# Layer 0 without a stage ahead of it: the input is normalised inside its projection, and most of the modulation is made at the last border

## The chip, the cores and the metric

The program runs on all 8 cores of one Trainium2 chip. Each core computes the four layers for all 4096 tokens and then its own share of what follows. The metric is the device time of the slowest core in microseconds (us). The engines are named PE (matrix products and transposes, with PEld for its weight loads), DVE (vector), ACT (activation functions), POOL (GpSimd) and SP (which issues the transfers).

## The reference, cut to what matters

```python
x = L0_attn_x                                        # (1, 4096, 256)
mod = (_silu(L0_c) @ L0_wmod).reshape(L0_c.shape[0], 6, 1, -1)
sa, ca, ga, sb, cb, gb = (mod[:, 0], ...)            # shift, scale, gate, twice
ga = (2 * (ga >= 0) - 1) * jnp.maximum(jnp.abs(ga), 0.25)   # gb likewise
h = _layernorm(x, axis=-1) * (1 + ca) + sa
x = x + ga * _L0_attn_ref(h, ...)                    # four layers, see below
h = _layernorm(x, axis=-1) * (1 + cb) + sb
x = x + gb * _L0_ffn_ref(h, ...)                     # 8 experts
mod = (_silu(L1_c) @ L1_wmod).reshape(L1_c.shape[0], 6, 1, -1)
...                                                  # second block, same shape

def _L0_attn_ref(x, Wq, bq, ...):
    for i in range(4):
        residual = x
        q, k, v = x @ Wq[i] + bq[i], x @ Wk[i] + bk[i], x @ Wv[i] + bv[i]
        Q, K = jax.nn.elu(q) + 1.0, jax.nn.elu(k) + 1.0
        KV, Ksum = (K * v).sum over tokens, K.sum over tokens
        V = Q * KV / (Q * Ksum + 1e-06)
        a = gelu(gelu(V @ Wo[i] + bo[i]))
        x = _ln(a + residual, ...)
        x = _ln(gelu(gelu(x @ W1[i] + b1[i]) @ W2[i] + b2[i]) + x, ...)
```

The sums over all tokens (`KV`, `Ksum`) stand between the projection of a layer and everything else in it. The change touches the making of `mod` and of the first `h`.

## The kernel before

Each product is made of three 32-bit products (`products`, L118): weight high part by data high part, weight low part by data high part, weight high part by data low part. So each weight and each tile of data is first rounded (the high part, `whi`, `x_h`) and then subtracted from itself (the low part, `wlo`, `x_l`).

The first stage is `setup` (L234). SP loads `prm`, the eight tiles of 512 tokens of x and the two modulation matrices `wmod`. PE multiplies all 24 columns' worth of modulation (two blocks of 12; a column is one 128x1 output, in two products over the 256 inputs). DVE measures each tile (`bn_stats`, `bn_aggr`), POOL takes the power -1/2 of the variance (`deviation`, L231), DVE subtracts and scales into `xn`, PE transposes to channels (L143), and ACT adds shift and scale while it copies to `xcur`. ACT and POOL also split the attention weights of layer 0 (`stage_a` to `whi`, `wlo`). A barrier of all engines ends the stage.

`layers` (L376) follows. A layer begins with its projection: NL = 9 units of 256, 384, 384 and six times 512 tokens. For a unit u, PE computes the products k, v and q (`product_of`); ACT makes the two halves of elu (`keys`, `queries`); DVE adds up (`key_sum`, `value_sum`, `query`), then rounds the tile of unit u+2 (`high`); POOL makes its low part (L588). In layers 0 to 2 the products of the units 6 to 8 stand in the order k6, k7, k8, v6, q6, v7, v8 behind those of unit 5, and q7, q8 come later. PE's results rotate over three pairs of PSUM banks, so the product of one kind waits until the earlier one in its banks is read. The other weights of a layer come in 8 parts (`part_of_rest`); ACT rounds each (L715) and POOL subtracts (L578).

Between projection and the rest of the layer is the border (`prologue`): DVE has the token sums, makes the values of the first tile, and PE goes on with the product by Wo. Where PE would idle there, `keep_busy` (L147) gives it transposes whose results nobody reads. In layers 0 to 2 late q products stand there too; layer 3 has none left, so its border, the last one, holds 30 + 9 + 20 + 9 such transposes.

The order on each engine is the order in which the code of its block is written; semaphores alone tie the engines together. SP too works its list in order, so a load that waits holds back those behind it.

Of the kernel before, what the change touches and what calls it, by code (L numbers as in the profile page):

```python
# [233 lines left out]
def setup(nc, m, io):  # L234

    with ExitStack() as ctx:
        sem = semaphores(nc, ctx)
        sb = lambda n, s, dt=F32: ctx.enter_context(nc.sbuf_tensor(n, s, dt))
        R_X, R_N = 4, 2
        PARTS_1 = 6  # L240
        xt = sb("xt", [P, R_X, NB, D])
        xn = sb("xn", [P, R_N, NB, D])
        stats, mv = (m.stats_a, m.stats_b), (m.mv_a, m.mv_b)
        veps, rstd = (m.veps_a, m.veps_b), (m.rstd_a, m.rstd_b)
        sc = sb("sc", [P, 2 * KC])
        sgn, mag = sb("sgn", [P, 4, KC]), sb("mag", [P, 4, KC])
        wm = m.wide[:].rearrange("p c n -> p (c n)")[:, 0:2 * KC * 6 * D].rearrange("p (l k n) -> p l k n", l=2, k=KC)
        prm_in, wmod_in, x_in = sem("prm_in"), [sem("wmod_in0"), sem("wmod_in1")], [sem("x_in%d" % r) for r in range(R_X)]
        s = named(sem, "su_", "ident_z whi_s silu_s mod_mm mod_cp mod_a mod_b mod_s st ag var rs nm back evac")
        block = ctx.enter_context(nc.Block())  # L250

        @block.sync
        def _(sp):
            x_rows = io["x"].rearrange("(t b p) d -> t p b d", b=NB, p=P)
            sp.dma_start(m.prm[:], io["prm"]).then_inc(prm_in, 16)
            sp.dma_start(xt[:, 0], x_rows[0]).then_inc(x_in[0], 16)
            sp.dma_start(wm[:, 0], io["wmod"][0]).then_inc(wmod_in[0], 16)
            for t in range(1, R_X):
                sp.dma_start(xt[:, t], x_rows[t]).then_inc(x_in[t], 16)
            sp.dma_start(wm[:, 1], io["wmod"][1]).then_inc(wmod_in[1], 16)  # L260
            for t in range(R_X, NT):

                sp.wait_ge(s["nm"], t - R_X + 1)
                sp.dma_start(xt[:, t % R_X], x_rows[t]).then_inc(x_in[t % R_X], 16)
                if t == R_X:
                    sp.dma_start(m.stage_a[:], io["wl0"][0, :, 0:W_O]).then_inc(m.stage_a_in, 16)

        @block.gpsimd
        def _(pool):
            pool.memset(m.minus_half[:], -0.5)  # L270
            pool.memset(m.ident[:], 0.0).then_inc(s["ident_z"], 1)
            pool.wait_ge(s["ident_z"], 1)
            pool.affine_select(out=m.ident[:], in_=m.ident[:], compare_op=ALU.not_equal, fill=1.0, base=0,
                               pattern=[[-1, P]], channel_multiplier=1).then_inc(m.constants, 1)
            pool.wait_ge(m.constants, 1)
            for t in range(NT):
                pool.wait_ge(s["var"], t + 1)

                wait(pool, s["nm"], t - 1)
                deviation(pool, m, rstd[t % 2], veps[t % 2], T).then_inc(s["rs"], 1)  # L280

            pool.wait_ge(s["whi_s"], 1)
            pool.tensor_tensor(m.wlo[:, 0:W_O], m.stage_a[:], m.whi[:, 0:W_O].bitcast(F32), ALU.subtract)

        @block.scalar
        def _(act):
            act.wait_ge(prm_in, 16)
            act.activation(sc[:], m.prm[:, COL_C:COL_C + 2 * KC], ACT.Silu).then_inc(s["silu_s"], 1)
            act.wait_ge(s["mod_s"], 1)
            for t in range(NT):  # L290
                act.wait_ge(s["back"], t + 1)
                for c in range(KC):
                    e = act.activation(m.xcur[:, c, t * T:(t + 1) * T], m.ps[:, 4 + 2 * (t % 2) + c, :], ACT.Identity,
                                       bias=m.mod(0, "sa", c), scale=m.mod(0, "ca", c))
                e.then_inc(s["evac"], 1)
                if t == NT - 3:

                    act.wait_ge(m.stage_a_in, 16)
                    act.activation(m.whi[:, 0:W_O], m.stage_a[:], ACT.Identity).then_inc(s["whi_s"], 1)

        @block.tensor
        def _(pe):
            def modulation(l, columns):
                for j in columns:
                    for k in range(KC):
                        mm = pe.matmul(m.ps[:, l, j:j + 1], wm[:, l, k, j * P:(j + 1) * P], sc[:, l * KC + k:l * KC + k + 1],
                                       start=k == 0, stop=k == KC - 1)
                mm.then_inc(s["mod_mm"], 1)

            pe.wait_ge(s["silu_s"], 1)  # L310
            pe.wait_ge(wmod_in[0], 16)
            modulation(0, range(6 * KC))
            pe.wait_ge(m.constants, 1)
            for t in range(NT):
                pe.wait_ge(s["nm"], t + 1)
# [3 lines left out]
                if 1 <= t <= PARTS_1:  # L319

                    if t == 1:
                        pe.wait_ge(wmod_in[1], 16)
# [2272 lines left out]
```

## Time and profile before

| | |
|---|---|
| median of 3 runs | 1464.7 us (1464.63 to 1466.09) |
| the profiled execution | 1466.5 us |
| its span, slowest core (3) | 1465.0 us |
| the other cores' spans | 1453.5 to 1464.6 us |
| busy PE, DVE, ACT, POOL | 1361.2, 931.0, 923.0, 712.1 us |

The span is the time from the first to the last instruction of one core; what lies around it is 1.5 us. Times of instructions are read from core 3. L12 is line 12 of the kernel before. "PEclk" is the clock that PE was granted, as a share of full speed (1.00 is 2.4 GHz, 0.50 is 1.2 GHz).

### The profile page before, as it was taken

How to read it: one execution, taken by the hardware profiler on the slowest of the kernel's cores; microseconds unless marked ns; L12 is line 12 of the kernel's file. 1: busy time of each engine (PE TensorE's matmuls, PEld its weight loads, DVE VectorE, ACT ScalarE, POOL GpSimd, SP SyncE). 2: the span in 40 equal slices, each digit the busy share in tenths (PEclk: the TensorE clock that was granted, in tenths of full speed). 3: DMA queues.
4: the chain of work that ended last, by engine and by line, in shares of the span. 5: the costliest groups of instructions: out<-in, count | busy, mean ns of one | idle time of the engine just before them, and what ended most of it. 6: DMA issues, size and time to landing. Idle time of an engine off the chain costs nothing. (4 is left out here: it accounts for less than half of the span.)

```text
span 1465.0 us, 23839 instructions; the slowest of 8 cores (1453.5 to 1465.0 us)
## 1 busy us (share of the span) xinstructions
PE 1361.2 (93%) x7302; PEld 1173.2 (80%) x7302; DVE 931.0 (64%) x1789; ACT 923.0 (63%) x1530; POOL 712.1 (49%) x555
## 2 busy tenths in 40 slices
PE   5899999999998999999999999999988899998897
PEld 5887888887878988888878888878776887777796
DVE  5568777863677778834686878635743666757431
ACT  1696676665986686576876766657645776647221
POOL 2443565556444655546535565565535584314411
PEclk9699999999999999999999999999998999999799
DMA  7110000000110000000100000000120534230000
GB/s 224 52 54 19 1 1 1 1 1 1 51 37 1 1 1 1 1 0 9 62 19 1 1 1 1 1 1 22 52 98 1 151 116 98 76 115 5 1 1 15
DMA packets 16082, 47.59 MB, mean 32 GB/s; under 512 B 1220, under 2 KB 7244, under 8 KB 13144
## 3 DMA queue, kind: packets, MB, share of 16 engines
q1 hardware_dynamic: 15960, 46.07, 10.3%
q8 instruction: 63, 1.03, 0.3%
q14 instruction: 59, 0.48, 0.1%
HBM read 45.52 MB, written 0.55 MB: 31 GB/s over the span
## 5 line engine op out<-in xcount | busy, mean ns | idle before, releaser
L633 POOL TENSOR_TENSOR h_l<-hf,h_h 128x512 fp32r<-128x512 f32 (+3 forms) x232 | 273.5, 1193 | 150.4 <-ACT h_h L790 150.4
L787 ACT ACTIVATE hf<-ps,prm 128x512 f32<-128x512 f32 (+3 forms) x232 | 148.3, 639 | 223.0 <-PE ps L932 120.7
L926 PE MATMUL ps<-x_h,whi 128*128 128x512 f32 (+3 forms) x464 | 178.3, 387 | 12.1 <-ACT h_h L790 8.1
L960 PE MATMUL ps<-h_h,whi 128*128 128x512 f32 (+3 forms) x464 | 170.9, 371 | 0.0
L961 PE MATMUL ps<-h_h,wlo 128*128 128x512 f32 (+3 forms) x464 | 169.9, 369 | 0.0
L927 PE MATMUL ps<-x_h,wlo 128*128 128x512 f32 (+3 forms) x464 | 169.8, 369 | 0.0
L1128 DVE RECIPROCAL V<-V 128x512 f32<-128x512 f32 (+3 forms) x50 | 150.4, 3013 | 7.0 <-POOL V L606 2.6
L790 ACT ACTIVATE h_h<-ps,prm 128x512 fp32r<-128x512 f32 (+3 forms) x232 | 147.2, 634 | 0.0
L964 PE MATMUL ps<-h_l,whi 128*128 128x512 f32 (+3 forms) x464 | 133.8, 369 | 4.5 <-POOL h_l L633 4.5
L932 PE MATMUL ps<-x_l,whi 128*128 128x512 f32 (+3 forms) x464 | 128.9, 369 | 0.9 <-DVE x_l L1161 0.8
L122 PE MATMUL ps<-x_h,whi 128*128 128x512 f32 (+4 forms) x316 | 116.1, 370 | 5.2 <-DVE x_h L1008 3.0
L123 PE MATMUL ps<-x_h,wlo 128*128 128x512 f32 (+4 forms) x316 | 114.9, 366 | 0.0
L231 POOL TENSOR_TENSOR rstd_b<-veps_b,minus_half 128x4 f32<-128x4 f32 (+2 forms) x38 | 53.4, 1405 | 122.2 <-DVE veps_b L219 89.4
L926 PEld LDWEIGHTS ps<-x_h,whi 128*128 128x128 f32 x464 | 88.2, 190 | 29.2 <-issue 18.3
L612 POOL TENSOR_TENSOR v_l<-V,v_h 128x512 fp32r<-128x512 f32 (+3 forms) x50 | 64.2, 1288 | 77.1 <-ACT v_h L739 77.1
L964 PEld LDWEIGHTS ps<-h_l,whi 128*128 128x128 f32 x464 | 84.9, 189 | 18.8 <-issue 5.3
L960 PEld LDWEIGHTS ps<-h_h,whi 128*128 128x128 f32 x464 | 87.5, 188 | 13.5
L961 PEld LDWEIGHTS ps<-h_h,wlo 128*128 128x128 f32 x464 | 87.6, 189 | 13.1
L927 PEld LDWEIGHTS ps<-x_h,wlo 128*128 128x128 f32 x464 | 88.3, 190 | 10.7
L932 PEld LDWEIGHTS ps<-x_l,whi 128*128 128x128 f32 x464 | 84.1, 188 | 15.6 <-issue 2.3
L127 PE MATMUL ps<-x_l,whi 128*128 128x512 f32 (+4 forms) x316 | 90.3, 367 | 1.4 <-POOL x_l L588 1.4
L588 POOL TENSOR_TENSOR x_l<-xcur,x_h 128x1024 fp32r<-128x1024 f32 (+4 forms) x28 | 60.9, 2182 | 54.6 <-DVE x_h L1008 54.6
(360 smaller groups left out, 3411.3 us busy)
## 6 DMA issues: line engine op xcount, KB each, us to landing
xcur<-in_wmoe SPq DMA_DIRECT2D x9, 1024.0 KB, 6.2
stage_b<-in_wl SPq DMA_DIRECT2D x16, 320.0 KB, 2.9
wide<-in_wmoe SPq DMA_DIRECT2D x5, 1024.0 KB, 5.5
xt<-in_x SPq DMA_DIRECT2D x8, 512.0 KB, 8.8
stage_b<-in_wl SPq DMA_DIRECT2D x16, 256.0 KB, 2.7
xcur<-in_wf SPq DMA_DIRECT2D x4, 1024.0 KB, 8.1
wide<-in_wmod SPq DMA_DIRECT2D x2, 1536.0 KB, 14.0
stage_a<-in_wl SPq DMA_DIRECT2D x4, 768.0 KB, 6.1
```

The lines of the kernel that those rows point to most:

```text
L122: pe.matmul(out, wh, mh, start=start and i == 0, stop=False)
L123: pe.matmul(out, wl, mh, start=False, stop=False)
L633: pool.tensor_tensor(h_l[:, n % R_HH, 0:w], hf[:, n % R_HF, 0:w], h_h[:, n % R_HH, 0:w].bitcast(F32), ALU.subtract).then_inc(s["h_l_s"], 1)
L787: act.activation(hf[:, n % R_HF, 0:w], ps[:, n % R_BANK, 0:w], ACT.Gelu_apprx_tanh, bias=vec(L, "b1", n))
L790: act.activation(h_h[:, n % R_HH, 0:w], ps[:, n % R_BANK, 0:w], ACT.Gelu_apprx_tanh, bias=vec(L, "b1", n)).then_inc(s["h_s"], 1)
L926: pe.matmul(ps[:, n % R_BANK, 0:w], wh, x_h[:, r, k, 0:w], start=k == 0, stop=False)
L927: pe.matmul(ps[:, n % R_BANK, 0:w], wl, x_h[:, r, k, 0:w], start=False, stop=False)
L932: mm = pe.matmul(ps[:, n % R_BANK, 0:w], wpair(W_1, k, FF, n)[0], x_l[:, r, k, 0:w], start=False, stop=k == KC - 1)
L960: pe.matmul(ps[:, 2 + c, 0:w], wh, h_h[:, n % R_HH, 0:w], start=n == 0, stop=False)
L961: pe.matmul(ps[:, 2 + c, 0:w], wl, h_h[:, n % R_HH, 0:w], start=False, stop=False)
L964: mm = pe.matmul(ps[:, 2 + c, 0:w], weight(whi, W_2, n, D, c), h_l[:, n % R_HH, 0:w], start=False, stop=n == FC - 1)
L1128: dve.reciprocal(out, out).then_inc(s["rec_s"], 1)
```

## The change

`setup` is gone, with its barrier. At the start of `layers` each engine gets a `bring_in`: the shift and scale columns of block 0 are made (4 columns of 24), the first three tiles of x are measured, and the first two are brought in (transposed and written to `xcur`), while the weights for k, v and q are split in three pieces by themselves. PE opens with 40 transposes of `keep_busy`. The other tiles are brought in during the units 0 to 5 of layer 0, in the tiles of the units (256, 384, 384, 512 ...): `BROUGHT_IN` says in which unit PE transposes and ACT writes a tile, DVE rounds it and POOL makes its low part, and `NORMED_IN`, one unit earlier, when DVE measures and normalises it. The room for x is three buffers that layer 0 doesn't use yet (`R_X` = 3), so a load waits until the tile three before it is normalised. In layer 0 POOL rounds the 8 parts of the other weights itself; ACT doesn't. The other 20 columns of modulation are made at the border of layer 3 in the place of all its `keep_busy` transposes (6, 3, 5 and 4 columns, and 2 behind the first products of the following turn), with `wmod` loaded before, and DVE finishes them there (`some_columns`, `other_columns`). The loads for the stage of the experts now also wait for the last of these columns.

```diff
-def setup(nc, m, io):
...
+        BROUGHT_IN = {0: (2,), 1: (3,), 2: (4,), 3: (5, 6), 4: (7,), 5: (8,)}
+        NORMED_IN = {0: (3,), 1: (4,), 2: (5, 6), 3: (7,), 4: (8,)}
+        HEAD_COLUMNS = 2 * KC
+        MOD_STEPS = (6, 3, 5, 4, 2)
...
         @block.sync
+            sp.dma_start(m.prm[:], io["prm"]).then_inc(prm_in, 16)
+            rows(0)
+            sp.dma_start(wm_head, io["wmod"][0][:, :, 0:HEAD_COLUMNS * P]).then_inc(wm_in, 16)
+            first_weights(W_K)
+            rows(1)
+            first_weights(W_V)
+            first_weights(W_Q)
+            rows(2)
+            part(0, 0)
+            rows(3)
...
             sp.wait_ge(s["tot_s"], LAYERS)
+            sp.wait_ge(s["mod_mm"], 1 + len(MOD_STEPS))
...
         @block.gpsimd
+                if L == 0:
+                    pool.wait_ge(stage_b_in[t % SLOTS], 16 * (t // SLOTS + 1))
+                    pool.tensor_scalar(whi[:, at:at + n], src, 1.0, None, ALU.mult).then_inc(s["high_s"], 1)
...
+                if L == 0:
+                    for v in BROUGHT_IN.get(u, ()):
+                        low(L, v)
+                    for v in NORMED_IN.get(u, ()):
+                        norm_in(v)
...
         @block.scalar
+            def bring_in():
+                act.wait_ge(prm_in, 16)
+                act.activation(sc[:], m.prm[:, COL_C:COL_C + 2 * KC], ACT.Silu).then_inc(s["silu_s"], 1)
+                first_high(W_K)
+                act.wait_ge(s["mod_s"], 1)
+                evac_in(0)
+                first_high(W_V)
+                first_high(W_Q)
+                evac_in(1)
...
                 keys(L, u)
+                if L == 0:
+                    for v in BROUGHT_IN.get(u, ())[:1]:
+                        evac_in(v)
                 if u in beside(L):
                     queries(L, u)
+                if L == 0:
+                    for v in BROUGHT_IN.get(u, ())[1:]:
+                        evac_in(v)
...
         @block.tensor
+            def channels_in(t):
+                pe.wait_ge(s["in_nm"], t + 1)
+                if t >= 2:
+                    pe.wait_ge(s["in_evac"], t)
+                to_channels(pe, ps, in_bank(t), xn[t % R_N], TILES[t][1], ident).then_inc(s["in_back"], 1)
+
+            def bring_in():
+                pe.wait_ge(m.constants, 1)
+                keep_busy(pe, ps, 6, ident, 40)
+                pe.wait_ge(s["silu_s"], 1)
+                pe.wait_ge(wm_in, 16)
+                modulation([(0, j) for j in range(HEAD_COLUMNS)], 3)
+                channels_in(0)
+                channels_in(1)
...
         @block.vector
+            def bring_in():
+                measure_in(0)
+                norm_in(0)
+                measure_in(1)
+                head_columns()
+                norm_in(1)
+                high(0, 0)
+                measure_in(2)
+                high(0, 1)
+                norm_in(2)
...
             def project(L, u):
+                if L == 0:
+                    key_sum(L, u)
+                    value_sum(L, u)
+                    for v in BROUGHT_IN[u]:
+                        high(L, v)
+                    for v in NORMED_IN.get(u, ()):
+                        measure_in(v)
+                    query(L, u)
+                    for v in NORMED_IN.get(u, ()):
+                        norm_in(v)
+                    return
```

The first place is the start of PE's program, up to the first product of layer 0. Before, it is the 24 columns (L306) and the transposes of all tiles; this is one piece of the difference.

```order
-L301 UNCONDITIONAL_BRANCH
-L306 MATMUL ps<-sc,wide 128x1 x24
-L143 MATMUL ps<-ident,xn 128x128 x16
-L306 MATMUL ps<-sc,wide 128x1 x4
...
 L821 UNCONDITIONAL_BRANCH
+L150 MATMUL ps<-ident 128x128 x40
+L827 MATMUL ps<-sc,wide 128x1 x8
+L143 MATMUL ps<-ident,ga 128x128 x4
+L143 MATMUL ps<-ident,f 128x128 x6
 L122 MATMUL ps<-x_h,whi 128x256
```

Ahead of the first product now stand 8 one-column products and 10 transposes; the other 54 transposes moved into the units.

The second place is DVE in a unit of 512 tokens, unit 4, of layer 0. L1030 and L1040 are the sums of keys and values, L1048 and L1055 the query, L1008 the rounding. Before:

```order
L1030 SCALAR_TENSOR_TENSOR neg,acc<-ps,neg 128x512 x2
L1040 SCALAR_TENSOR_TENSOR neg,acc<-ps,prm,neg 128x512 x2
L1048 TENSOR_SCALAR neg<-neg 128x1024
L1055 SCALAR_TENSOR_TENSOR wide<-neg,wide 128x2x512
L1008 CAST h_h<-xcur 128x1024
L1008 CAST x_h<-xcur 128x1024
```

And after, the same unit:

```order
L1152 SCALAR_TENSOR_TENSOR neg,acc<-ps,neg 128x512 x2
L1162 SCALAR_TENSOR_TENSOR neg,acc<-ps,prm,neg 128x512 x2
L1130 CAST h_h<-xcur 128x1024
L1086 BN_STATS stats_a<-V 128x6 x4
L1090 BN_AGGR mv_a<-stats_a 128x2 x4
L1093 TENSOR_SCALAR veps_a<-mv_a 128x4
L1170 TENSOR_SCALAR neg<-neg 128x1024
L1177 SCALAR_TENSOR_TENSOR wide<-neg,wide 128x2x512
L1101 TENSOR_SCALAR ga<-V,mv_a,rstd_a 128x256 x4
```

The measuring stands between the sums and the query, and the normalising (L1101) behind the query, last in the unit.

The third place is PE at the last border, from the end of the projection to the product by W1. L881, L882 and L886 are the product by Wo, L136 and L143 transposes of data. Before, with the rows of L881 and L882 that repeat left out:

```order
L150 MATMUL ps<-ident 128x128 x30
...
L886 MATMUL ps<-v_l,whi 128x320 x4
L150 MATMUL ps<-ident 128x128 x9
L136 MATMUL ps<-ident,ga 128x128 x4
L136 MATMUL ps<-ident,ga 64x128 x2
L150 MATMUL ps<-ident 128x128 x20
L143 MATMUL ps<-ident,ga 128x128 x4
L143 MATMUL ps<-ident,ga 128x64 x2
L150 MATMUL ps<-ident 128x128 x9
L926 MATMUL ps<-x_h,whi 128x320
```

After:

```order
L827 MATMUL ps<-sc,wide 128x1 x12
...
L927 MATMUL ps<-v_l,whi 128x320 x4
L827 MATMUL ps<-sc,wide 128x1 x6
L136 MATMUL ps<-ident,ga 128x128 x4
L136 MATMUL ps<-ident,ga 64x128 x2
L827 MATMUL ps<-sc,wide 128x1 x10
L143 MATMUL ps<-ident,ga 128x128 x4
L143 MATMUL ps<-ident,ga 128x64 x2
L827 MATMUL ps<-sc,wide 128x1 x8
L974 MATMUL ps<-x_h,whi 128x320
```

Every filling transpose gave its place to one-column products; the order of the rest is the same.

## Rows read from the trace of the kernel before

**Rows 1.** The page: busy time of the engines.

```profile
PE 1361.2 (93%) x7302; PEld 1173.2 (80%) x7302; DVE 931.0 (64%) x1789; ACT 923.0 (63%) x1530; POOL 712.1 (49%) x555
```

**Rows 2.** Windows: length, busy of PE, PEld, DVE, ACT, POOL, PEclk, DMA share, GB/s.

```profile
0.00:51.40 51.40, 32.37 (x160) 31.73 (x161) 29.31 (x118) 14.43 (x19) 14.26 (x18) 0.81 0.53 160
51.40:97.90 46.50, 45.67 (x216) 39.99 (x217) 26.47 (x63) 37.90 (x63) 23.83 (x14) 0.92 0.25 76
97.90:121.60 23.70, 22.65 (x98) 17.95 (x97) 18.37 (x37) 19.64 (x31) 10.49 (x10) 1.00 0.15 43
```

**Rows 3.** Timeline of PE: start, us, instruction, idle before it.

```profile
13.81 10.37 PE L306 MATMUL ps<-sc,wide 128*128 128x1 f32 x48 [13.81 <-DMA wide<-in_wmod]
...
51.41 0.55 PE L122 MATMUL ps<-x_h,whi 128*128 128x256 f32 x1 [2.97 <-DVE x_h L1008]
...
117.12 0.63 PE L127 MATMUL ps<-x_l,whi 128*128 128x512 f32 x2
```

**Rows 4.** Timeline of DVE, the first two tiles of x.

```profile
8.67 1.41 DVE L348 BATCH_NORM_STATS2 stats_a<-xt 128x6 f32<-128x256 f32 x4 [8.67 <-DMA xt<-in_x]
...
15.21 1.41 DVE L348 BATCH_NORM_STATS2 stats_b<-xt 128x6 f32<-128x256 f32 x4 [4.37 <-DMA xt<-in_x]
```

**Rows 5.** Transfers from 0 to 80 us, in 2 us slices.

```profile
GB/s 0 81 201 320 336 259 341 329 286 258 269 346 268 240 47 257 28 237 12 5 0 0 0 0 0 0 224 287 145 0 126 22 0 0 131 4 0 46 85 0
```

**Rows 6.** Timeline from 35 to 40 us: one tile of the first stage.

```profile
35.93 1.40 DVE L348 BATCH_NORM_STATS2 stats_a<-xt 128x6 f32<-128x256 f32 x4
...
36.26 1.94 PE L143 MATMUL ps<-ident,xn 128*128 128x128 f32 x8
...
38.09 1.38 DVE L363 TENSOR_SCALAR xn<-xt,mv_b,rstd_b 128x256 f32<-128x256 f32 x4
38.29 1.22 POOL L231 TENSOR_TENSOR rstd_a<-veps_a,minus_half 128x4 f32<-128x4 f32 x1 [2.24 <-DVE veps_a L355]
38.30 1.45 ACT L293 ACTIVATE xcur<-ps,modc 128x512 f32<-128x512 f32 x2 [2.01 <-PE ps L143]
```

**Rows 7.** Timeline of DVE in units 0 and 3 of layer 0.

```profile
57.73 0.42 DVE L1030 SCALAR_TENSOR_TENSOR neg<-ps,neg 128x256 f32<-128x256 f32 x1 [5.92 <-ACT neg L685]
...
78.91 0.69 DVE L1030 SCALAR_TENSOR_TENSOR neg<-ps,neg 128x512 f32<-128x512 f32 x1 [1.84 <-ACT neg L685]
...
83.46 0.69 DVE L1048 TENSOR_SCALAR neg<-neg 128x1024 f32<-128x1024 f32 x1 [1.63 <-ACT neg L685]
84.62 1.23 DVE L1055 SCALAR_TENSOR_TENSOR wide<-neg,wide 128x1024 f32<-128x1024 f32 x1 [0.47 <-ACT wide L700]
85.76 0.69 DVE L1008 CAST x_h<-xcur 128x1024 fp32r<-128x1024 f32 x1
```

**Rows 8.** Timeline of DVE and POOL where they overlap.

```profile
100.44 2.85 POOL L588 TENSOR_TENSOR x_l<-xcur,x_h 128x1024 fp32r<-128x1024 f32 x1
...
101.36 3.01 DVE L1055 SCALAR_TENSOR_TENSOR wide<-neg,wide 128x1024 f32<-128x1024 f32 x1 [0.33 <-ACT wide L700]
```

**Rows 9.** Timeline of PE at the last border.

```profile
1057.84 0.39 PE L881 MATMUL ps<-v_h,whi 128*128 128x320 f32 x1 [2.43 <-ACT v_h L739]
...
1063.73 2.35 PE L150 MATMUL ps<-ident 128*128 128x128 f32 x20
1068.45 0.89 PE L143 MATMUL ps<-ident,ga 128*128 128x128 f32 x6 [2.38 <-DVE ga L224]
1069.28 2.18 PE L150 MATMUL ps<-ident 128*128 128x128 f32 x9
...
1074.75 0.39 PE L926 MATMUL ps<-x_h,whi 128*128 128x320 f32 x1 [0.95 <-ACT h_h L790]
```

**Rows 10.** Windows at the last border, columns as in rows 2.

```profile
1070.00:1072.00 2.00, 2.00 (x10) 2.00 (x9) 2.00 (x3) 1.59 (x4) 0.00 (x0) 0.50 0.93 393
```

**Rows 11.** Timeline of SP, the loads behind the last border.

```profile
1054.13 0.38 SPq L564 DMA_DIRECT2D wide<-in_xT  x1
...
1137.56 0.33 SPq L1342 DMA_DIRECT2D wide<-in_wmoe  x1
```

More of the change, by code:

```diff
@@ L551, in _, with rows @@
         def _(sp):
[L552 to L557 removed]
+            def rows(t):
+                a, w = TILES[t]
+                wait(sp, s["in_nm"], t - R_X + 1)
+                sp.dma_start(xt[t % R_X][:, 0:w // P], io["x"][a:a + w].rearrange("(b p) d -> p b d", p=P)).then_inc(x_in[t % R_X], 16)
@@ new lines, in _ @@
+            sp.dma_start(m.prm[:], io["prm"]).then_inc(prm_in, 16)
[8 more added lines that the diff above has]
+            rows(3)
+            part(0, 1)
+            rows(4)
+            part(0, 2)
+            part(0, 3)
+            rows(5)
+            rows(6)
@@ new lines, in _ @@
+            part(0, 4)
+            rows(7)
+            part(0, 5)
+            rows(8)
+            part(0, 6)
+            part(0, 7)
+            next_weights(0)
+            for L in range(1, LAYERS):
+                for t in range(PARTS):
+                    part(L, t)
+                    if L == LAYERS - 1 and t == SLOTS - 1:
+                        sp.wait_ge(s["v_s"], KC * g_of(L, 0))
+                        sp.dma_start(wm_rest, io["wmod"][0][:, :, HEAD_COLUMNS * P:]).then_inc(wm_late, 16)
+                        sp.dma_start(wm_last, io["wmod"][1]).then_inc(wm_late, 16)
@@ L822, in _, with modulation, mod_step @@
         def _(pe):
+            def modulation(columns, bank):
+                for l, j in columns:
+                    for k in range(KC):
+                        w, n = (wm_last, j) if l else ((wm_rest, j - HEAD_COLUMNS) if j >= HEAD_COLUMNS else (wm_head, j))
+                        mm = pe.matmul(ps[:, bank, 6 * KC * l + j:6 * KC * l + j + 1], w[:, k, n * P:(n + 1) * P], sc[:, l * KC + k:l * KC + k + 1],
+                                       start=k == 0, stop=k == KC - 1)
+                mm.then_inc(s["mod_mm"], 1)
+            def mod_step(i):
+                if i == 0:
+                    pe.wait_ge(wm_late, 32)
+                at = sum(MOD_STEPS[:i])
+                modulation(COLUMNS[at:at + MOD_STEPS[i]], MOD_BANKS[i > 0])
+            def channels_in(t):
[11 more added lines that the diff above has]
+                channels_in(1)
             def tokens_b(L, t):
@@ L1078, in project @@
                     high(L, END)
-                if L and u == 0:
+                if u == 0:
                     measure_b(L - 1, END)
@@ L2522, in build_program @@
         m = shared(nc, ctx)
-        setup(nc, m, io)
         layers(nc, m, io)
```

307 lines of the change are left out of this document (163 added, 144 removed).

## The prediction

> **What bounds the kernel now.** I read the busy times first: PE works 93% of the span [rows 1], so time is won only where PE stands idle, or by taking work from it. The windows by stage show where [rows 2]: the first stage ends at 51.4 us, and PE is busy 32.4 us of it, much of that with one-column products and transposes; the units 0 to 5 of layer 0 then fill 46.5 us with PE busy 45.7; products 7 in number follow up to 117.6 us, and at 121.6 the border is passed. The timeline of PE gives the marks [rows 3]: first product of layer 0 at 51.41, and the last two matmuls of the product v8 from 117.12, at 2.8/12 us each (below), so v8 ends at 117.6. From there the border goes its way (value sums, quotient, product by Wo), the same before and after. So the front of the kernel is judged by one number, the end of v8. From 97.9 the 7 products take 19.7 us, 2.8 us each of 12 matmuls for 512 tokens, in proportion 2.1 for 384 and 1.4 for 256.
>
> **First term: when does the first product start?** Before, 51.4. After, it waits for tile 1 of x to be transposed, which stands ahead of it on PE. In the first stage DVE waited for tile 0 until 8.67 and for tile 1 until 15.21 [rows 4]. Summed from the transfer rates [rows 5], 1.4 MB had been moved at 8.67, though only 0.6 MB were asked for up to and with tile 0 (`prm` 83 KB and 512 KB); at 15.21, 3.5 MB for 2.6. So a load is seen about 0.85 MB, some 2.5 us, after its own bytes. In the new order tile 0 ends at 0.34 MB, the modulation columns at 0.85, the k weights at 1.1, tile 1 at 1.5, the v and q weights at 1.75 and 2.0, tile 2 at 2.4. With the same rates they are seen at 8.0, 9.5, 10.3, 11.8, 12.6, 13.3 and 14.5 us.
> From tile 1 on: measuring 512 tokens takes from 35.93 to 38.09, 2.16 us [rows 6]; 384 take 1.6, so 13.4. POOL's power is 1.2, so 14.7. Normalising 384 at 1.38 per 512 is 1.0, and with a hop 15.9. Six transposes at 1.94/8 us each at the slow clock [rows 6] make 17.2. The columns are not late: the 8 products in the order are 16 records (the first 24 in the program were 48 records of 0.216 us [rows 3]), 3.5 us behind 40 transposes that end near 10.3; with four transposes of tile 0 that is 14.7, and ACT writes tile 0 until 15.6. What is late is the low part of tile 0: POOL's subtraction of the v weights stands ahead of it, and the first product stalls about 0.9 us inside. First product 17.2 us: **34.2 us earlier**. Bounds: 15.5 if the 40 transposes bring the full clock and the loads come as fast as the bytes, 19.5 if both go badly.
>
> **Second term: how long do the units take?** Work moves into them. PE gets 54 transposes, at the full clock 2.35/20 us each [rows 9], 6.3 us; from 17.2 PE alone would then need 0.9 + 46.5 + 6.3 + 19.7 and end v8 at 90.6. ACT is busy 37.9 in the units [rows 2]; it loses the rounding of six parts (0.7 each) and gains seven tiles of 1.45 or less: 43, covered. POOL is busy 23.8 [rows 2]; it gains seven powers (8.5) and the rounding of six parts, which no row shows: below by nothing, above by the two-operand work of POOL in the row where it was longest, 2.85 x 640/1024 = 1.8 each [rows 8]. Even that makes 43 in all, so POOL's length is covered. DVE is busy 26.5 and gains 3.54 (2.16 + 1.38) for each of six tiles of 512 and 2.7 for one of 384: 50.4 of work without its waits. It has no room left beside PE, and its order decides: normalising stands last in the unit, and PE's transposes of that tile stand between v and q of the next. So PE waits for the end of DVE's unit.
> I follow that loop. The first key sum came 6.3 us after the first product (57.73 [rows 7]), table load of ACT included; with the late low part inside, 23.0 now, as the q weights are ready. Unit 0: ACT writes tile 2 only behind PE's q0, until 27.6; rounding, measuring tile 3, query (ACT's exponential and positive part come after the writing) and normalising end at 32.8. A further 512 unit on DVE is: key and value sums 2.8, rounding 0.6, measuring 2.2, query 0.7 + 1.2 [rows 7], normalising 1.4, so 8.9; with 384 sums 8.3; with two tiles in a unit 3.5 more. Ends of normalising: tile 4 at 41.1; tiles 5 and 6 in unit 2 at 51.5 and 52.9; tile 7 in unit 3 at 65.6, because DVE's rounding of tile 6 waits 3 us for ACT, which writes that tile behind its queries; tile 8 in unit 4 at 74.8. PE transposes it and does q5 until 78.6, and 7 products later v8 ends at **98.2**. That is 19.4 us before 117.6.
> Two prices this leaves out. The query waits for ACT's positive part, which comes 0.3 to 0.4 after my time in each of four units: 1.5 us. And DVE meets POOL: plus-one took 1.23 at 84.62 [rows 7], but 3.01 at 101.36, begun while POOL's instruction ran from 100.44 to 103.29; it ended 1.1 after that one [rows 8], so it waited for it. POOL now works more, and just behind DVE's rounding. Nothing bounds the price but the rows: 0 to 1.8 us a unit. I take 0.8 in five units, nearer the small end, since one meeting of this size among six units is what the 26.5 busy us of DVE had before: 4 us (0 to 9).
> On this the Trainium skill has a rule ("SBUF — State Buffer", section "SBUF: two separate sides"): DVE's two-port or two-input instructions and POOL's share one port pair as an exclusive lock, and the loser stands still for the whole instruction. By it each of the measuring's last step, minus-one and plus-one can lose up to one POOL instruction, 1.2 to 2.9 us by the rows, which would give the 9 us and a gain of 6 instead of 11.
>
> **Third term: the last border.** 68 transposes go and 40 one-column products in the program, 80 in the trace, come: 24, 12, 20, 16 and 8. At 0.216 us each, as in the first stage, or 0.12, half of it rounded up, the first 24 take 5.2 or 2.9; the 30 transposes before them took 3.5 at 0.117 and PE then still waited 2.4 for ACT, which covers both [rows 9]. The 12 take 2.6 or 1.4; 9 transposes stood there. The 20 take 4.3 or 2.4, where 20 transposes took 2.35 and PE then waited 2.4. The 16 take 3.5 or 1.9, where 9 took 2.18: only these are on the path, up to 1.4. The 8 behind the first products take 1.7 or 1.0 where PE waited 0.95 for ACT: up to 0.8. The granted clock was 0.50 here even with the transposes [rows 10]. One-column products ran at 0.216 for 10.4 us on end in the first stage [rows 3], so PE will more likely come out of the border at the slow pace: 1 us more. Sum **3 us lost** (0 to 6). Without the wait that covers them the first 24 would cost up to 1.7. The loads of the next stage, issued from 1054.13, now go out some 20 us later; about 5 MB at the 0.3 MB per us of [rows 5] take 17, so they are in by 1095, and SP's next load, of the experts' own stage, was issued at 1137.56 [rows 11]. DVE's new small work comes while it waits for ACT. Layers 1 and 2 have no row changed but the semaphore counts: nothing.
>
> **Sum.** Gain at v8 19.4 - 1.5 - 4 = 13.9, less 3: 10.9. The profiled execution, 1466.5 (span 1465.0 and 1.5 around), would go to 1455.6; it lies 1.8 above the median, so against 1464.7: **1454 us**.
>
> **Rivals.** (a) DVE's order doesn't bind, since its waits are filled and PE runs on: v8 ends at 90.6, gain 27, less 3: 1441 us. For it: the sums over the units, DVE 50.4 and PE 52.8. Against it: PE needs each tile at a fixed place and DVE delivers last in its unit. Between (a) and mine lie mild versions, 1442 to 1448.
> (b) The units stretch more: locks 9 us, and PE, which now idles 1 to 4 us per unit, is granted half clock for spells; the border did this before [rows 9, 10]. Six us more: 1460 us.
> (c) Slower: half clock through most of the projection. Eight transposes took 1.94 at half and would take 0.94 at full [rows 6, 9], so work at half costs double. The gain is eaten when v8 comes at 114.6 or later (117.6 less the 3 lost at the border); PE alone is at 90.6, so from 24 us of full-speed work done at half. With 30 us of it v8 ends at 120.6, and the kernel takes 1471 us. For it: the first stage, with its waits, was at a PEclk of 0.81 on the mean. Against it: the units before were at 0.92 [rows 2], the slow part being their start.
> (d) The change does nothing: excluded, the first product can't need 51 us when its data are there at 15.
> The Trainium skill's "TensorE: Matmul & The Clock Gate" (section "HAM oscillation — how this bites in real kernels") says that idle gaps on PE bring its clock down to half; that is the mechanism of (b) and (c).
>
> **How the numbers follow.** My case (1449 to 1458): 0.5. (a) with its mild versions: 0.25. (b): 0.18. (c): 0.04. The rest, 0.03, is what I don't see. The range 1443 to 1461 leaves out the far end of (a), (c) and part of (b). A measurement of this kernel tells 0.2%, 3 us, from no change. Slower by more: (c) and part of the rest, 0.05; within: the far end of (b), 0.04; faster 0.91.
>
> **What would show it.** First product at 17 (15.5 to 19.5). PE idle before L143 in the units 1 to 4, released by DVE's L1101; DVE waiting once for ACT in unit 3; DVE's L1170 and L1177 with means above 0.69 and 1.23. v8 ended at 98 to 105. At the last border the one-column products at 0.216 and 1 to 5 us more from the end of the projection to the second W1 product. It is wrong if PE shows no such idle time (a), or if PEclk in the windows of layer 0 is well under 1.00 (b, c).

## The result: slower, by 1.1%, with the profile after

| | before | changed |
|---|---|---|
| median, runs on one chip | 1465.2 us (4 runs) | 1481.7 us (4 runs, 1478.2 to 1484.9) |
| ratio | | 1.0111, interval [1.0086, 1.0136] |
| the profiled execution's span | 1465.0 us, core 3 | 1481.3 us, core 0 |

I had said 1454 us, range 1443 to 1461. The kernel is slower than before. (Left out of every comparison and count are runs in which the cores of a whole die, or of both, had a much lower mean clock, down to 0.80; they came with the kernel before and with its variants alike.) In the changed kernel L1101 is the normalising on DVE, L1130 the rounding of a tile (`high`), L1170 and L1177 minus-one and plus-one of the query, L514 and L516 POOL's rounding and subtraction of the weights, L630 ACT's writing of a tile into `xcur`, L827 the one-column products.

The cores of the changed kernel, span and mean granted clock:

```profile
core 0: 1481.3 us, clock 0.946
core 1: 1481.0 us, clock 0.950
core 2: 1466.6 us, clock 0.969
core 3: 1464.4 us, clock 0.974
core 4: 1473.7 us, clock 0.954
core 5: 1478.3 us, clock 0.952
core 6: 1468.8 us, clock 0.957
core 7: 1479.9 us, clock 0.948
```

They fall into two kinds. Cores 2 and 3 have a mean clock of 0.97 and end at 1466.6 and 1464.4; the other six have 0.946 to 0.957. So there are two losses to find, and I read the first on core 3. (Its span hides that loss: it entered the experts' stage at 1146.1 us, in the kernel before at 1139.8, but needed 318.2 us for the rest instead of 325.2. That rest takes 316 to 325 us on the cores of either kernel.) The page's busy times, of core 0, answer to [rows 1]:

```profile
PE 1374.6 (93%) x7274; PEld 1183.6 (80%) x7274; DVE 943.1 (64%) x1787; ACT 919.9 (62%) x1526; POOL 725.7 (49%) x567
```

PE is 13.4 us busier than before, though it has 28 records fewer. Windows of core 3 (columns as in [rows 2]): layer 0 from the first product to the product by Wo, the stretch from there to the product by Wo of layer 1, and two pieces of the units.

```profile
16.20:122.80 106.60, 81.90 (x368) 69.18 (x366) 77.08 (x184) 64.13 (x102) 57.37 (x40) 0.87 0.19 61
122.80:438.40 315.60, 303.93 (x1582) 259.15 (x1582) 218.72 (x398) 221.91 (x366) 167.69 (x131) 1.00 0.04 11
60.00:70.00 10.00, 7.92 (x32) 6.84 (x33) 6.46 (x15) 3.51 (x5) 2.08 (x2) 0.66 0.23 79
80.00:90.00 10.00, 8.03 (x27) 6.73 (x28) 7.40 (x20) 3.35 (x5) 4.90 (x3) 0.60 0.30 105
```

From the first product to Wo took 106.6 us; before, 51.4 to 121.6, so 70.2. The stretch behind it, up to the product by Wo of layer 1, is 315.6, as before (121.6 to 436.7, 315.1). The whole loss of the front lies in the units: PE was busy 81.9 of 106.6 us, at a mean clock of 0.87. The timeline of PE, core 3, for the front:

```profile
1.94 6.56 PE L150 MATMUL ps<-ident 128*128 128x128 f32 x40 [1.94 <-POOL ident L503]
...
14.99 1.51 PE L143 MATMUL ps<-ident,f 128*128 128x128 f32 x6 [4.32 <-DVE f L1101]
16.16 0.56 PE L122 MATMUL ps<-x_h,whi 128*128 128x256 f32 x1
```

The 40 transposes, then the six of tile 1, then the first product at 16.2 (17.1 on core 0). I had said 17.2. The 35 us are there, and by Wo, at 122.8, they are gone: 1.2 us later than before. The last matmuls of v8, by which I had judged the front, end at 119.0 (before: 117.6):

```profile
118.40 0.63 PE L127 MATMUL ps<-x_l,whi 128*128 128x512 f32 x2
```

Where do they go? Units 1 and 2 on core 3, all engines:

```profile
41.22 1.15 POOL L231 TENSOR_TENSOR rstd_a<-veps_a,minus_half 128x4 f32<-128x4 f32 x1 [0.23 <-DVE veps_a L1093]
...
42.36 1.94 POOL L514 TENSOR_SCALAR whi<-stage_b 128x640 fp32r<-128x640 f32 x1
42.54 3.58 DVE L1101 TENSOR_SCALAR ga<-x,mv_a,rstd_a 128x256 f32<-128x256 f32 x4
44.44 1.53 POOL L516 TENSOR_TENSOR wlo<-stage_b,whi 128x640 fp32r<-128x640 f32 x1
...
46.38 1.36 PE L143 MATMUL ps<-ident,ga 128*128 128x128 f32 x8 [4.67 <-DVE ga L1101]
...
47.40 0.67 PE L122 MATMUL ps<-x_h,whi 128*128 128x384 f32 x1
...
47.84 1.45 ACT L630 ACTIVATE xcur<-ps,modc 128x512 f32<-128x512 f32 x2 [5.11 <-PE ps L143]
...
51.29 0.69 DVE L1130 CAST x_h<-xcur 128x1024 fp32r<-128x1024 f32 x1 [2.87 <-PE ps L127]
```

The last of the four normalising instructions, alone:

```profile
44.36 1.76 DVE L1101 TENSOR_SCALAR ga<-x,mv_a,rstd_a 128x256 f32<-128x256 f32 x1
```

Read it as a ring. POOL's power ends at 42.37, and POOL at once begins to round a part of the weights (1.94), then subtracts (1.53, until 45.97). DVE begins normalising tile 4 at 42.54 and needs 3.58 us for what took 1.38 in [rows 6]. Of its four instructions, 0.40 each elsewhere, the three beside the rounding took 0.80, 0.40 and 0.85; the last, beside the subtraction, took 1.76 and ended 0.15 behind it. PE has waited 4.67 us for it and transposes; the q product of this unit stands behind those transposes and starts at 47.40. ACT writes the tile, and DVE's rounding (L1130, at 51.29) has waited 2.87 us more, not for ACT but for that q product, since it writes into the buffer that the product reads. Behind the rounding stand measuring, query and the next normalising, for which PE waits again. The waits of core 3 from 17 to 122 us (us in total, times, longest) add it up:

```profile
PE ps L143 <- DVE f L1101: 16.5, 3, 7.1
PE ps L143 <- DVE ga L1101: 6.0, 2, 4.7
...
DVE x_h L1130 <- PE ps L127: 8.4, 3, 2.9
DVE h_h L1130 <- ACT xcur L630: 4.7, 2, 3.7
DVE neg L1170 <- ACT neg L676: 4.3, 2, 2.5
```

Then the second kind of loss. Windows of core 0, the one from 100 to 240 us, and one at the last border:

```profile
100.00:240.00 140.00, 135.86 (x679) 122.92 (x679) 96.51 (x160) 93.39 (x161) 66.60 (x63) 0.81 0.03 8
1073.00:1100.00 27.00, 25.85 (x113) 25.16 (x114) 14.73 (x24) 8.88 (x18) 7.52 (x9) 0.53 0.13 44
```

The granted clock is 0.81 for 140 us, and it is 0.81 in every shorter window inside as well. So it is a level of its own, and not a mean of the levels 0.50 and 1.00, as the 0.81 of the first stage in [rows 2] is. The profiled execution of before has no such level. On cores 0 and 1 it lasts from 93 to 255 us, on cores 4 to 7 from 43 to 204 with the half clock in between. On core 0, Wo of layer 0 to Wo of layer 1 takes 325.9 us instead of 315.6 on core 3; on cores 4 to 7 it takes 320.

The last border, on core 3, answers to [rows 9]:

```profile
1054.48 2.75 PE L827 MATMUL ps<-sc,wide 128*128 128x1 f32 x24
1060.31 0.61 PE L922 MATMUL ps<-v_h,whi 128*128 128x320 f32 x1 [3.08 <-ACT v_h L738]
...
1067.06 3.78 PE L827 MATMUL ps<-sc,wide 128*128 128x1 f32 x20
1071.79 1.49 PE L143 MATMUL ps<-ident,ga 128*128 128x128 f32 x6 [0.95 <-DVE ga L224]
1073.21 3.57 PE L827 MATMUL ps<-sc,wide 128*128 128x1 f32 x16
```

The first 24 one-column products take 2.75 at full clock; the 20 take 3.78 and the 16 take 3.57, so 0.19 to 0.22 each. The granted clock was at half for 27 us on end on core 0 (0.53 over the window 1073 to 1100), where before it came in spells of 3.4. From the product by Wo of layer 3 to PE's first transposes in the experts' stage before took 81.2 us (mean of the cores), and now 85.5.

### The profile page after: what moved, and what is told of

Its sections match the earlier page's. It is cut to its first block and busy times, and to the rows that moved or that the text cites. A ratio compares the mean times of both kernels' runs of the same rounds, so it can differ in the third digit from the quotient of the medians.

```text
span 1481.3 us, 23810 instructions; the slowest of 8 cores (1464.4 to 1481.3 us)
## 1 busy us (share of the span) xinstructions
PE 1374.6 (93%) x7274; PEld 1183.6 (80%) x7274; DVE 943.1 (64%) x1787; ACT 919.9 (62%) x1526; POOL 725.7 (49%) x567
## 5 line engine op out<-in xcount | busy, mean ns | idle before, releaser
L974 PE MATMUL ps<-x_h,whi 128*128 128x512 f32 (+3 forms) x464 | 181.3, 393 | 11.3 <-ACT h_h L789 7.0
L975 PE MATMUL ps<-x_h,wlo 128*128 128x512 f32 (+3 forms) x464 | 173.3, 376 | 0.0
L980 PE MATMUL ps<-x_l,whi 128*128 128x512 f32 (+3 forms) x464 | 132.0, 377 | 0.7 <-DVE x_l L1293 0.5
L975 PEld LDWEIGHTS ps<-x_h,wlo 128*128 128x128 f32 x464 | 91.0, 196 | 10.9
L980 PEld LDWEIGHTS ps<-x_l,whi 128*128 128x128 f32 x464 | 86.8, 195 | 15.9 <-issue 2.3
```

Source lines behind the costliest of these rows:

```text
L974: pe.matmul(ps[:, n % R_BANK, 0:w], wh, x_h[:, r, k, 0:w], start=k == 0, stop=False)
L975: pe.matmul(ps[:, n % R_BANK, 0:w], wl, x_h[:, r, k, 0:w], start=False, stop=False)
L980: mm = pe.matmul(ps[:, n % R_BANK, 0:w], wpair(W_1, k, FF, n)[0], x_l[:, r, k, 0:w], start=False, stop=k == KC - 1)
```

## The experiments

Each was timed with the kernel before on the same chip, but the chips differ between groups. So I also compare marks inside the traces: "Wo 0" is the start of the product by Wo of layer 0, on the mean over the cores without the 0.81 clock (before: 120.6), and "border" the time from Wo of layer 3 to the experts, on the mean of the cores. What a run wins at Wo 0 is counted from the 124.7 of `after_again`, the changed kernel on another chip.

| kernel | us | ratio to before | Wo 0 | border |
|---|---|---|---|---|
| after (the changed kernel) | 1481.7 | 1.0111 [1.0086, 1.0136] | 124.0 | 85.5 |
| after_again | 1474.8 | 1.0081 [1.0051, 1.0111] | 124.7 | 86.2 |
| act_rounds | 1471.5 | 1.0037 [1.0012, 1.0062] | 116.6 | 86.8 |
| norm_first | 1460.9 | 0.9966 [0.9949, 0.9982] | 109.8 | 86.5 |
| both | 1460.0 | 0.9975 [0.9948, 1.0003] | 108.7 | 86.1 |
| old_border | 1474.7 | 1.0070 [1.0047, 1.0094] | 124.0 | 81.2 |
| filled | 1475.5 | 1.0078 [1.0055, 1.0101] | 119.5 | 86.2 |
| q_ahead | 1473.7 | 1.0041 [1.0017, 1.0065] | 113.8 | 85.6 |
| both_padded | 1452.9 | 0.9936 [0.9911, 0.9960] | 108.9 | 80.1 |
| nf_padded | 1454.0 | 0.9929 [0.9901, 0.9957] | 110.1 | 79.9 |

**The lock** (a DVE instruction that takes longer beside one of POOL's). ACT rounds the parts of the weights in layer 0 again.

```diff
-                if L == 0:                      # POOL, split_rest
-                    pool.tensor_scalar(whi[:, at:at + n], src, 1.0, None, ALU.mult)...
-                if L and u < NL - 3:            # ACT, project
+                if u < NL - 3:
                     rest_of_weights(L, u)
...
```

(likewise for the parts 6 and 7)

> The changed kernel, but ScalarE again rounds the eight parts of the weights in layer 0 and POOL only subtracts; nothing is left out. Theory 1 (locks stretch the units): the normalising at L1101, 3.5 to 3.6 us a block of four in the changed kernel while POOL's rounding runs, falls to 1.4 to 1.8; five units shorten by up to 2 us each, so the product by Wo of layer 0 starts at 113 to 118 instead of 122.8 (core 3) and the kernel is 5 to 10 us faster than the changed one: 1472 to 1477. Theory 2 (the ring of waits norm, transposes, q product, rounding of x sets the units): the norm is shorter but DVE then waits longer for the q product; Wo at 119 or later, time within 3 us of 1481.7. Theory 3 (the granted clock of 0.81 between 43 and 255 us makes the loss): it stays on 6 of 8 cores whatever the units do, and the time stays above 1470.

Wo 0 came 8 us earlier, and at 116.6 on core 3, inside theory 1's range. The 0.81 was seen in 4 of 8 runs, and on no core of the profiled one, where Wo 0 moved all the same: so theory 3 doesn't explain the front. Core 3:

```profile
40.80 1.70 POOL L513 TENSOR_TENSOR wlo<-stage_b,whi 128x640 fp32r<-128x640 f32 x1
41.02 2.60 DVE L1096 TENSOR_SCALAR ga<-x,mv_a,rstd_a 128x256 f32<-128x256 f32 x4
```

Normalising still takes 2.60, 1.2 more than 1.38: the rounding's part of the lock is gone, and the subtraction's is left.

**The ring, cut on DVE.** Normalising goes ahead of the rounding and the query.

```diff
                     for v in NORMED_IN.get(u, ()):
                         measure_in(v)
+                    for v in NORMED_IN.get(u, ()):
+                        norm_in(v)
+                    for v in BROUGHT_IN[u]:
+                        high(L, v)
                     query(L, u)
```

(with the two loops taken from where they stood, and POOL's power ahead of its subtraction)

> The changed kernel, but in layer 0 DVE measures and normalises the next tile right behind the value sum, ahead of the rounding of x and of the query; POOL's power moves ahead of its subtraction likewise. Theory 2 (ring of waits): PE's transposes no longer wait for DVE's unit to end, the waits of PE at L143 for L1101 (16.5 + 6 us on core 3) shrink to under 6, and Wo of layer 0 starts at 105 to 113 instead of 122.8; 1466 to 1474. Theory 1 (locks): L1101 keeps its 3.5 us and the gain is half of that. Theory 3 (clock at 0.81): whatever Wo does, the time from there to the product by Wo of layer 1 stays 320 to 326 instead of 315, and the total stays above 1465.

> Both edits at once: ScalarE rounds the parts, and DVE normalises ahead of the rounding of x and the query. If theories 1 and 2 each hold, the gains add: first product at 17, Wo of layer 0 at 100 to 108, so 14 to 20 us earlier than before's 121.6; with the border's 4 us lost, 1449 to 1455 if the clock is full, and 1460 to 1470 if the granted clock of 0.81 still comes on most cores (theory 3).

`norm_first` alone took 15 us off the units, more than theory 2 had asked for in time (1460.9, expected 1466 to 1474), and no core showed 0.81 in its 8 runs. DVE and POOL on its core 3:

```profile
38.54 1.04 POOL L231 TENSOR_TENSOR rstd_a<-veps_a,minus_half 128x4 f32<-128x4 f32 x1 [1.18 <-DVE veps_a L1093]
...
39.69 1.38 DVE L1101 TENSOR_SCALAR ga<-x,mv_a,rstd_a 128x256 f32<-128x256 f32 x4 [1.35 <-POOL rstd_a L231]
...
41.82 2.60 POOL L526 TENSOR_TENSOR x_l<-xcur,x_h 128x1024 fp32r<-128x1024 f32 x1 [2.24 <-DVE x_h L1130]
...
42.32 2.91 DVE L1177 SCALAR_TENSOR_TENSOR wide<-neg,wide 128x768 f32<-128x768 f32 x1 [0.18 <-DVE neg L1170]
```

Normalising takes 1.38 in every unit, though POOL still rounds: at that moment POOL stands idle. The lock has moved to plus-one, 2.91 instead of 0.96 here and 1.4 to 2.0 too long in each of the six units, and PE doesn't wait for plus-one itself, only for the sums behind it. So its price was less in its length than in its place. What PE waits for in the units has changed:

```profile
PE ps L122 <- DVE neg L1152: 9.1, 6, 2.0
PE ps L143 <- DVE ga L1101: 3.4, 3, 1.7
PE ps L143 <- DVE f L1101: 1.4, 1, 1.4
```

The long waits for the normalised tile are gone (4.8 us in all, from 22.5), and the rest is DVE's sums, which free PE's banks. With both edits, 1 us more at Wo. The times of all runs can't be told apart, but 3 of the 10 of `both` had the 0.81; its seven others took 1459.1 on the median, against 1460.9. So once the ring is cut, the lock costs 1 to 2 us, the gains of the two edits don't add up, and my 1449 to 1455 was missed.

**The last border.** Transposes again, and the rest of the modulation left out.

```diff
-                modulation(COLUMNS[at:at + MOD_STEPS[i]], MOD_BANKS[i > 0])
+                keep_busy(pe, ps, 0, ident, (30, 9, 20, 8)[i])   # and 1 more transpose
```

> The changed kernel, but at the last border PE does transposes again (31, 10, 21, 9 and 1) in place of the one-column products, and DVE sets the modulation's columns to a constant: the rest of the modulation is left out, its loads stay. Term 3 of the prediction says the border costs 3 us (0 to 6), the trace of the changed kernel says 3.8 to 5.0 from the product by Wo of layer 3 to the experts: this kernel is 3 to 5 us faster than the changed one, 1477 to 1479, with 82 to 83 us in that stretch. If the stretch stays at 86 or more, the loads or what stands ahead of the border cause it.

The border is back at 81.2, 5.0 us less than in the changed kernel, with the loads still in place. Its time, 1474.7, doesn't show that by itself, since all its 8 runs had the 0.81 clock on some cores.

> The changed kernel as it is, beside the next three on one chip, for a base of comparison. Wo of layer 0 at 121 to 128, PE at half clock for 24 to 31 us between 15 and 130 us, and granted clock 0.81 on at least one pair of cores; 1474 to 1482.

On this chip only 2 of 7 runs had the 0.81 clock, on the first one all 4. The five without took 1474.1 on the median, the two with 1481.4 and 1480.1.

**The half clock in the units.** More transposes on PE while it waits.

```diff
+                if filler:
+                    pe.wait_ge(s["in_evac"], t)
+                    keep_busy(pe, ps, 6, ident, filler)      # 28
                 pe.wait_ge(s["in_nm"], t + 1)
```

> The changed kernel, with 28 more transposes on PE in each wait for a normalised tile in the units 1 to 5 of layer 0 (3.2 us at full clock); DVE, ScalarE and POOL are untouched and nothing is left out. If PE's half clock lengthens the ring (transposes and q product at twice their time), the 24 to 31 us at half shrink to under 10, and Wo of layer 0 comes 6 to 12 us earlier, at 112 to 118; the kernel 1466 to 1472. If only DVE's order and locks count, the fillers change the clock but Wo stays within 3 us of the changed kernel's. If they delay the transposes themselves, Wo comes later. If the 0.81 follows from the alternation of waits and dense work, it is seen on fewer cores than in the changed kernel.

Core 3, DVE's wait for the q product, and the window of the units:

```profile
DVE x_h L1133 <- PE ps L127: 2.8, 3, 1.3
...
17.00:118.50 101.50, 90.78 (x507) 79.08 (x506) 77.16 (x184) 63.49 (x101) 56.55 (x38) 0.95 0.21 65
```

The clock was 0.95 on the mean instead of 0.87, DVE's wait for q fell from 8.4 to 2.8 us, and Wo 0 came 5.2 us earlier, somewhat less than the 6 to 12 expected. But all 5 runs had the 0.81 clock on one to four cores, which took the gain back, and that was expected on fewer cores, not in more runs. The fillers didn't fill every wait, either: PE still stood still for 9.0 us before L143 on core 3, up to 4.0 at a time.

**The ring, cut on PE.** One line: the q product stands ahead of the transposes.

```diff
-                early = BROUGHT_IN.get(u, ())[:1] if L == 0 and u else ()
+                early = ()
```

> The changed kernel, but in the units 1, 2, 4 and 5 of layer 0, and in unit 3 for the first of its two tiles, PE does the q product of the unit ahead of the transposes of the incoming tile; DVE, ScalarE and POOL keep their order and nothing is left out. Ring theory: the q product fills PE's wait for L1101, DVE's rounding at L1130 no longer waits for it (8.4 us in 3 waits in the changed kernel) but for ScalarE's writing of the tile, 1.45 behind the transposes; each unit loses 1.4 to 2.8 us, and the half clock gets shorter: Wo of layer 0 at 113 to 119 where the granted clock isn't 0.81, against 124 to 126. Rival: ScalarE's writing, which then comes behind the q product, takes the place of the wait one for one: Wo within 2 us of the changed kernel's.

The waits of PE, then of DVE, core 3:

```profile
PE ps L143 <- DVE f L1101: 7.3, 3, 2.7
PE ps L143 <- DVE ga L1101: 3.4, 1, 3.4
...
DVE h_h L1130 <- ACT xcur L630: 3.6, 2, 3.3
DVE x_h L1130 <- ACT xcur L630: 2.2, 4, 0.9
```

PE's wait for the normalised tile fell from 22.5 to 10.7 us, DVE's rounding waits 5.8 for ACT and no more for PE, and Wo 0 came 10.9 us earlier. This is the ring, shown from the other side, with lock and order on DVE untouched. (The 10.9 are not the price of DVE's wait alone, as q now also fills PE's wait for the tile.) In 6 of 9 runs some cores had the 0.81 clock: 1474.3 us on the median, and 1464.6 for the three without.

**The border, padded.** Transposes between the one-column products, nothing left out.

```diff
                 for l, j in columns:
+                    keep_busy(pe, ps, 0, ident, between)     # 4, 3, 4, 2, 0
```

> The kernel with both cures in layer 0, and at the last border the one-column products interleaved with transposes (4, 3, 4, 2 and 0 per column; 60 in all); nothing is left out. From Wo of layer 3 to the experts 85.8 to 87 us now, 80.3 to 82 in the kernel before. If PE's half clock of 27 us on end behind the one-column products is the loss, the stretch falls to 81 to 83 and the kernel takes 1453 to 1456. If the number of instructions is the loss, the padding makes it longer, 88 or more, and 1461 or more.

> The same padding of the border on the kernel that only normalises first (POOL still rounds). 1454 to 1457 if the half clock was the border's loss, so 0.6% faster than the kernel before; Wo of layer 0 stays 109 to 111, as POOL's lock of the normalising (3.5 instead of 1.4) is then covered by PE's products.

> The best kernel so far (ScalarE rounds, DVE normalises first, padded border; 1452.9) with PE's q product ahead of the transposes as well. In it PE waits 3.7 us in all for L1101's tiles and 8.6 for the sums that free its banks; q first can fill at most the 3.7. If so Wo of layer 0 comes at 105 to 108 and the kernel takes 1449 to 1453; if the tile is then brought in late for the product after it, Wo comes at 109 to 112 and the kernel takes 1453 to 1457.

The window 1046 to 1060 (core 3) of `norm_first`, then of `both_padded`:

```profile
1046.00:1060.00 14.00, 12.65 (x56) 12.16 (x56) 9.05 (x15) 2.73 (x5) 3.78 (x4) 0.50 0.01 1
```

```profile
1046.00:1060.00 14.00, 13.03 (x115) 12.58 (x114) 10.64 (x18) 4.36 (x8) 2.16 (x3) 1.00 0.01 1
```

61 transposes more, and the border is 6 us shorter: the clock is full. Both padded kernels beat the kernel before, 1452.9 and 1454.0 against 1465.6, and the changed one. `all_padded` gave two runs, 1453.8 and 1454.7, with Wo 0 at 109.0: the q product ahead brings nothing that shows once DVE normalises first.

**What brings the 0.81?** Runs with it (a core whose mean granted clock is 0.96 or less): before 2 of 55; the changed kernel 6 of 11 (4 of 4 and 2 of 7 on two chips); `act_rounds` 4 of 8, `old_border` 8 of 8, `filled` 5 of 5, `q_ahead` 6 of 9; the kernels that normalise first 4 of 34. Three kernels to tell pauses from the early start:

```diff
+                if L == 0 and u:     # before_paused; nf_paused: pause(10) in unit 1 to 5
+                    pause(20)        # after_late: pause(85) ahead of norm_in(1)
                 key_sum(L, u)
```

> The kernel before, with DVE held some 8 us by 20 small multiplications into a spare buffer ahead of the key sum in each of the units 1 to 5 of layer 0; nothing is left out. PE then works and stands still in turn, as in the changed kernel, but from 51 us on. Theory P (pauses bring the 0.81): at least half of the runs show a pair of cores whose mean granted clock is 0.95 to 0.96 and a spell of some 160 us at 0.81 from layer 0 on, in the profiled run a window 150:200 at 0.81 on some cores. Theory S (the early start does): none, as in the kernel before. The pauses themselves cost 5 times 4 to 6 us, so 1486 to 1500.

> The kernel that normalises first (1460.9, no such spell in 8 runs), with 10 small multiplications on DVE, some 4 us, ahead of the key sum in the units 1 to 5 of layer 0. Theory P: the spell at 0.81 comes back in at least half of the runs, and the time is 1480 to 1492. Theory S alone is excluded already by that kernel's 8 runs, unless the DVE order matters in another way; without the spell the time is 1470 to 1480, as only the pauses cost.

> The changed kernel with 85 small multiplications on DVE, some 30 us, ahead of the normalising of the second tile, so that its first product comes at 45 to 52 as in the kernel before; the units keep their pauses. Theory P: the spell at 0.81 is seen as often as in the changed kernel, in at least half of the runs. Theory S: it is gone. The time is that of the changed kernel and some 30 us, less what the units win as all loads are in by then (up to 3): 1500 to 1512.

Core 0, window 150 to 200 us, of `before_paused` and of `nf_paused`; on all eight cores of both the row has 0.81:

```profile
150.00:200.00 50.00, 45.96 (x252) 40.79 (x251) 33.80 (x60) 30.79 (x60) 17.88 (x22) 0.81 0.05 14
```

```profile
150.00:200.00 50.00, 47.08 (x273) 45.31 (x272) 35.64 (x53) 31.64 (x65) 23.53 (x25) 0.81 0.00 1
```

All 10 runs of the three show it, and in their profiled executions all eight cores do. Two kernels that had it in 2 of 55 and in 0 of 8 runs get it in all (2 of 2 and 4 of 4) by nothing but pauses in layer 0's units, one with its first product at 51 us. Theory P stands, the early start is not needed. The pauses cost more than I had said in two of the kernels, 1514 and 1501 us; the third took 1511, as expected. It isn't the sum of PE's waits, though: on core 3, `norm_first` has 13.9 us of them in the units, at most 2.0 at a time, and had the 0.81 in none of 8 runs, while `filled` with 9.7 us, up to 4.0 at a time, had it in all 5. Whether the length of a single wait decides, or something else in the work between dense products, is open.

## Why the prediction was wrong, by its steps

**First term: right.** First product 17.1 on core 0, and 16.2 to 17.9 on the cores (said: 17.2, bounds 15.5 to 19.5). It is 34 us earlier, as said.

**Second term: this step failed.** Ends of normalising, core 3:

| tile | 3 | 4 | 5 | 6 | 7 | 8 | end of v8 |
|---|---|---|---|---|---|---|---|
| said | 32.8 | 41.1 | 51.5 | 52.9 | 65.6 | 74.8 | 98.2 |
| measured | 32.5 | 46.1 | 61.8 | 63.1 | 81.7 | 95.3 | 119.0 |

(My 98.2 is without the 5.5 us of the two prices left out there; the forecast was 103.7.) The start was right, and then each of four units took 4.4 to 5.9 us more than my loop. I followed DVE's list of work and left out one edge of it: the rounding of a tile writes into the buffer of the tile two before it and waits for that one's q product, which now stands behind the transposes of the tile just normalised. So DVE and PE wait for each other in turn (8.4 us in 3 waits, not in my sum), where I let PE's q product run beside. The sign that I had named, PE idle before L143 until L1101, is there, with 22.5 us; its size is what I had wrong. Putting q ahead of the transposes on PE gave 10.9 us, and taking normalising ahead of the rounding on DVE 14.9. That the ring set the units is shown by both.

Second, I had placed the lock on the measuring's last step, minus-one and plus-one, at 4 us in all, 9 at most. Minus-one and plus-one were not held at all (0.55 and 0.96 for 768 elements, 0.69 and 1.22 for 1024), and the measuring's last step by 0.5 us in four units. It fell on the normalising, in every one of the units 0 to 4: 3.51, 3.58, 3.63, 3.58 and 2.35 instead of 1.38, so 9.8 us, on the ring. The nearest row I had, [rows 8], was of an instruction with two inputs, and I took normalising to be safe. Lifting about half of it gave 8.1 us at Wo. The Trainium skill ("SBUF — State Buffer", section "SBUF: two separate sides") says that DVE is held by an exclusive lock when it has two inputs or works in its two-port mode. The trace agrees with an exclusive lock for POOL's subtraction, behind whose end the instruction of 1.76 ended by 0.15. It doesn't for POOL's rounding, beside which one of three ended at 43.67, in its midst (POOL's spans are rough, though). L1101 has one input tensor and two scalars per partition; whether it works in the two-port mode no row tells, but held it was.

Third, PE's half clock: my forecast had none in the units. The mean was 0.87 there, and raising it to 0.95 was worth 5.2 us (`filled`). These three shares don't add up, as they are parts of one ring. Rival (c) named the half clock as its mechanism and v8 at 114.6 as the point from which it decides; v8 came at 119.0, but mostly through waits: on core 3 PE was at half for 27.4 us between its first product and that point, so for 14 us of full-speed work at most where (c) had asked for 24, and raising the clock alone won 5.2.

**Third term: mis-sized, inside its bounds.** Said 3 (0 to 6), measured 5.0 (86.2 less 81.2, `old_border`; 4.3 in the first profile). I counted the products' length and 1 us for the slow pace; what costs is that PE was at half clock for up to 27 us from there on, where transposes kept it to spells of 3.4. Padding the columns with transposes won these 5 us back and 1 more. The Trainium skill ("TensorE: Matmul & The Clock Gate", section "HAM oscillation — how this bites in real kernels") puts this down to idle gaps. Here PE was busy 12.65 of 14 us in the row above, with one-column products among them, and was at 0.50 throughout; with transposes between them, 1.00.

**Not in the prediction at all: the clock of 0.81.** It costs 7 us in the changed kernel (1481 against 1474.1) and 9.7 in `q_ahead`. No row of before shows this level, and no rival of mine had it. The Trainium skill has it ("TensorE: Matmul & The Clock Gate", Part 1, the note on the peak-current limiter): 13/16 of the clock on a whole die once three of its cores do dense matmuls, for as long as the load lasts. The level agrees. The rest doesn't in the runs compared here: the kernel before has all eight cores in dense products for 1000 us on end at 1.00, the 0.81 came on pairs of cores too (0 and 1, but not 2 and 3), and went some 160 us after it came (158 to 163), while the same load went on. By that rule the kernel before would have been at 0.81 throughout in each of them.

The sum, with these: 18.0 us at Wo (said 13.9 earlier, measured 4.1 later), 2.0 at the border, 7 for the clock: 27 us of the 27.7 by which I missed.

## What to carry to other kernels

When work moves off a serial stage into a loop, don't cost the loop by the sum of each engine's work: write down every wait of every instruction in it, buffers that must come free included, and follow one turn around all engines; work that others wait for goes ahead of work that nobody waits for. A wait's cover counts as work too: what stands in it must keep the clock up, and one-column products didn't. And look at every core's clock, not only at the slowest one's.

## What the runs showed of the hardware

- A granted clock of 0.81 by pairs of cores (0 and 1, 2 and 3, and so on), from 6 to 107 us after the first dense product, and over 158 to 163 us later, in all 42 traced cores that had it, spells of half clock between. Pauses alone brought it in 6 of 6 runs of two kernels that had it without them in 2 of 55 and 0 of 8. Its price was 7 to 10 us.
- A DVE instruction with one input tensor and two per-partition scalars, 0.40 us by itself, took 1.76, 1.63 and 1.38 us beside a subtraction of POOL (two inputs), and ended 0.15 us behind it each time. Beside a rounding of POOL (one input, 1.94 us) three of them took 0.80, 0.40 and 0.85.
- One-column products: 24 took 2.75 us at full clock, 0.115 each, and 0.19 to 0.22 at half. A border with them left the clock at half for 27 us though PE was 90% busy (12.65 of 14 us); 2 to 4 transposes per column kept it full.
